# Attention scores of a fused layer: q and k in two fp32r halves instead of three bf16 parts, heads of even and odd number in different halves of the partitions

**Profiler page.** One profiled execution on the slowest core, in us unless ns is written; L12 is line 12 of the kernel. 1 busy time (PEld: TensorE's weight loads), 2 busy tenths in 40 slices (PEclk: granted clock), 3 DMA queues, 4 the chain that ended last, 5 costly groups with the idle time before them and its releaser, 6 DMA issues. The chain is left out here.

```text
span 1228.0 us, 25330 instructions
## 1 busy us (share of the span) xinstructions
PE 1055.1 (86%) x8340; PEld 790.4 (64%) x8340; DVE 780.7 (64%) x1796; ACT 733.7 (60%) x1500; POOL 577.1 (47%) x675
## 2 busy tenths in 40 slices
PE   4788829888888888888898762999999999999996
PEld 3667714344444444444444341999999999999996
DVE  4666527666677777777777552666666666666663
ACT  4565604555565555555555521877777777777774
POOL 2565612332244544444545555344555555555552
PEclk9899957999999999999999955999999999999998
DMA  5586799787877777888773711699999999999993
GB/s 168 169 234 184 203 163 124 95 101 105 122 113 109 108 113 105 114 110 123 113 107 111 250 49 36 218 327 336 341 328 339 337 325 340 335 330 338 333 334 70
DMA packets 212640, 241.31 MB, mean 197 GB/s; under 512 B 53006, under 2 KB 187613, under 8 KB 212547
## 3 DMA queue, kind: packets, MB, share of 16 engines
q1 hardware_dynamic: 195810, 222.05, 72.9%
q0 software_dynamic: 15552, 17.30, 7.6%
q10 hardware_dynamic: 1188, 0.85, 0.2%
HBM read 197.70 MB, written 41.68 MB: 195 GB/s over the span
## 5 line engine op out<-in xcount | busy, mean ns | idle before, releaser
L1006 ACT ACTIVATE pt<-ps 128x512 f32<-128x512 f32 (+1 forms) x352 | 193.2, 563 | 217.4 <-PE ps L869 199.9
L1282 POOL DMA_INDIRECT out_rows<-yg,tab x64 | 155.0, 2422 | 209.2 <-DMA out_rows<-yg,tab 183.6
L1316 PE MATMUL ps<-xgT,w_sb 128*128 128x128 f32 x2048 | 240.5, 276 | 0.0
L1316 PEld LDWEIGHTS ps<-xgT,w_sb 128*128 128x128 f32 x2048 | 235.0, 193 | 0.1
L1072 DVE CUSTOM_DVE_ANT_0 masked_scores<-ps,tri 128x384 bf16<-128x384 f32 (+1 forms) x256 | 155.2, 620 | 83.9 <-PE ps L824 76.4
L1400 DVE TENSOR_TENSOR w_lo<-w_sb,w_hi 128x2048 fp32r<-128x2048 f32 x64 | 146.7, 2293 | 61.0 <-ACT w_hi L1365 61.0
L1365 ACT CAST w_hi<-w_sb 128x2048 fp32r<-128x2048 f32 x64 | 121.5, 1899 | 88.1 <-PE ps L1333 87.9
L824 PE MATMUL ps<-qk 96*128 96x384 bf16 (+3 forms) x512 | 144.6, 315 | 26.8 <-DMA gb_sb<-bias_parts 20.8
L743 POOL TENSOR_SCALAR_AFFINE_SELECT pt<-pt 128x512 f32<-128x512 f32 x128 | 80.8, 643 | 183.9 <-ACT pt L1006 183.7
L1370 ACT ACTIVATE hT<-ps,b1T 128x128 f32<-128x128 f32 x512 | 146.4, 369 | 9.5 <-PE ps L1316 3.8
L1331 PE MATMUL ps<-w_hi,h_hi 128*128 128x256 f32 x512 | 151.3, 296 | 0.0
(11 more groups left out here) (157 smaller groups left out, 1815.4 us busy)
## 6 DMA issues: line engine op xcount, KB each, us to landing
w_sb<-in_L_ffn_w SPq DMA_DIRECT2D x128, 1024.0 KB
qk_parts<-parts SPq DMA_DIRECT2D x96, 192.0 KB, 2.9
qk<-qk_parts SPq DMA_DIRECT2D x32, 576.0 KB
qk<-qk_parts SPq DMA_DIRECT2D x96, 128.0 KB
qk<-qk_parts SPq DMA_DIRECT2D x96, 64.0 KB
x_sb<-in_x SPq DMA_DIRECT2D x8, 512.0 KB, 4.9
v_rows<-va SPq DMA_DIRECT2D x8, 512.0 KB, 3.6
vs<-v_rows SPq DMA_DIRECT2D x32, 128.0 KB, 8.2
```

What stands on the lines that cost most here:

```text
L1006: act.activation(dst, src, ACT.Exp).then_inc(b_exp, 1)
L1282: pool.indirect_dma_start(out=out, out_offset=bass.IndirectOffsetOnAxis(ap=tab[:, a.s - 1, 0:1].bitcast(U32), axis=0), in_=yg[:, a.u], in_ ...
L1316: mm = pe.matmul(ps[:, 2 + 2 * (a.u % 2) + n // 4, (n % 4) * P:(n % 4 + 1) * P], w1_sb[:, a.u, c, n * P:(n + 1) * P], xgT[:, a.u % 2, c, : ...
```

**Old kernel.**

| | before |
|---|---|
| median of 3 runs (lowest, highest) | 1232.65 us (1231.84, 1235.18) |
| the profiled execution | 1229.78 us |
| its span | 1228.0 us |
| PE, PEld busy | 1055.1, 790.4 us |
| DVE, ACT, POOL busy | 780.7, 733.7, 577.1 us |
| 100 to 140 us (`project`): PE, DVE, ACT, POOL busy; clock; DMA | 33.10, 24.94, 25.70, 27.41 of 40 us; 0.91; 174 GB/s |
| 155 to 170 us (between the stages): PE busy; clock at the end | 0.00 us; 0.50 |
| 175 to 200 us (start of `attend`): clock; DMA | 0.50; 132 to 164 GB/s |
| 400 to 500 us (`attend`): PE, PEld, DVE, ACT, POOL busy; clock | 87.02, 46.24, 76.78, 56.55, 49.42 of 100 us; 1.00 |
| 740 to 1228 us (`experts`): PE, PEld busy; clock | 455.53, 439.26 of 488 us; 0.97 |

**Computes.**

```python
scale = np.float32(1.0 / np.sqrt(D))
q = _heads(x @ Wq + bq)
k = _heads(x @ Wk + bk)
v = _heads(x @ Wv + bv)
att = jnp.einsum('bhqd,bhkd->bhqk', q, k) * scale
att = jnp.where(causal[None, None], att, -jnp.inf)
y = jnp.einsum('bhqk,bhkd->bhqd', jax.nn.softmax(att, axis=-1), v)
qc = _heads(x @ Wcq + bcq)
kc = _heads(cross_input @ Wck + bck)
vc = _heads(cross_input @ Wcv + bcv)
attc = jnp.einsum('bhqd,bhkd->bhqk', qc, kc) * scale
y = y + jnp.einsum('bhqk,bhkd->bhqd', jax.nn.softmax(attc, axis=-1), vc)
...
x = x + attention(layernorm(x))          # y @ Wp + bp
x = x + experts(layernorm(x))            # top 3 of 64, hidden 1024, gelu
```

**Patch.**

`project` writes two fp32r halves (the rounded value and the rest) instead of three bf16 parts: ACT's cast of the second part and POOL's subtraction for the third are gone, and DVE writes its difference straight into the second half. POOL's preparations for `attend` are no longer tied to the chunks. In `attend` the contraction has 3 x 16 rows and three of maxima. Even heads lie on partitions 0 to 50, odd ones on 64 to 114. A of number k takes the heads of parity k, B of number k those of the other parity. The causal mask of the first two query tiles is one wide matmul ahead of the scores of two heads. The numbers of A and of B per unit go from 13 to 14. The cross scores by key become one matmul of 128 rows for two heads. POOL writes the slot table behind the masks of the first two key blocks instead of ahead of them. The maxima go out in two transfers of fp32 rows.

```diff
-KQ = 6 * D
+HALF = P // 2
+Q_ROWS, CQ_ROWS, K_ROWS = range(3)
+KQ = 3 * D
...
-NA, NB, NO = 13, 13, NT + 1
+NA, NB, NO = 14, 14, NT + 1
...
-    qk_d = dram("qk_parts", [B, U, 3, G, D, PARTS, S], BF16)
-    ck_d = dram("ck_parts", [H, D, PARTS, B * SC], BF16)
+    qk_d = dram("qk_halves", [B, U, 3, G, D, 2, S], F32)
+    ck_d = dram("ck_halves", [H, D, 2, B * SC], F32)
...
-            def third_part(g, kind):
-                pool.wait_ge(second_ready, g + 1)
-                pool.tensor_tensor(parts[:, g % RING, part(kind, 2)], rest[:, g % RING], parts[:, g % RING, part(kind, 1)],
-                                   ALU.subtract).then_inc(parts_ready, 1)
...
-                    wait(pe, rest_ready, g - 3)
+                    wait(pe, parts_ready, g - 3)
...
-            def second_part(g, kind):
-                act.wait_ge(rest_ready, g + 1)
-                act.copy(parts[:, g % RING, part(kind, 1)], rest[:, g % RING]).then_inc(second_ready, 1)
...
-                dve.scalar_tensor_tensor(out=rest[:, g % RING], in0=ps[:, BANKS[g % 4], :], scalar=scaled[:, BIAS[kind], oc:oc + 1],
-                                         in1=parts[:, g % RING, part(kind, 0)], op0=ALU.add, op1=ALU.subtract).then_inc(rest_ready, 1)
+                dve.scalar_tensor_tensor(out=parts[:, g % RING, part(kind, 1)], in0=ps[:, BANKS[g % 4], :],
+                                         scalar=scaled[:, BIAS[kind], oc:oc + 1], in1=parts[:, g % RING, part(kind, 0)].bitcast(F32),
+                                         op0=ALU.add, op1=ALU.subtract).then_inc(parts_ready, 1)
...
+        def rows(parity, count):
+            return slice(parity * HALF, parity * HALF + count)
...
-                src, dst = qk_d[a.b, a.u], qk[:, a.u]
-                R = PARTS * D
-                sp.dma_start(dst[0:R].rearrange("p w g n -> p (w g) n"),
-                             src.rearrange("w g d i n -> (d i) (w g) n")).then_inc(qk_in[a.u], 16)
-                for i, (qi, ki) in enumerate(((0, 1), (1, 2), (0, 2))):
-                    rows = slice(R + i * D, R + (i + 1) * D)
-                    sp.dma_start(dst[rows, Q:K].rearrange("p w g n -> p (w g) n"),
-                                 src[Q:K, :, :, qi].rearrange("w g d n -> d (w g) n")).then_inc(qk_in[a.u], 16)
-                    sp.dma_start(dst[rows, K], src[K, :, :, ki].rearrange("g d n -> d g n")).then_inc(qk_in[a.u], 16)
+                for p in range(2):
+                    src = qk_d[a.b, a.u].rearrange("w (x p) d i n -> p w x d i n", p=2)[p]
+                    at = p * HALF
+                    sp.dma_start(qk[at:at + 2 * D, a.u].rearrange("p w x n -> p (w x) n").bitcast(F32),
+                                 src.rearrange("w x d i n -> (d i) (w x) n")).then_inc(qk_in[a.u], 16)
+                    sp.dma_start(qk[at + 2 * D:at + 3 * D, a.u, Q:K].rearrange("p w x n -> p (w x) n").bitcast(F32),
+                                 src[Q:K, :, :, 0].rearrange("w x d n -> d (w x) n")).then_inc(qk_in[a.u], 16)
+                    sp.dma_start(qk[at + 2 * D:at + 3 * D, a.u, K].bitcast(F32),
+                                 src[K, :, :, 1].rearrange("x d n -> d x n")).then_inc(qk_in[a.u], 16)
...
-                if a.back(LAG + 5).exists:
-                    scatter(a.back(LAG + 5))
                 if b.exists:
                     mask(b, 0)
                     mask(b, 1)
+                if a.back(LAG + 5).exists:
+                    scatter(a.back(LAG + 5))
...
-                if k < 11:
-                    t = 0 if k < 1 else 1 if k < 3 else 2 if k < 7 else 3
-                    first, count = ((0, 4), (0, 2), (2, 2), *((h, 1) for h in range(4)), *((h, 1) for h in range(4)))[k]
+                at = rows(k % 2, KQ)
+                if k < 12:
+                    t = k // 2 if k < 4 else k // 4 + 1
+                    pairs = range(2) if t < 2 else (k % 4 // 2,)
                     w = P * (t + 1)
-                    for i in range(count):
-                        h = first + i
-                        mm = pe.matmul(ps[:, bank, i * w:(i + 1) * w], qk[0:KQ, a.u, Q, h, t * P:(t + 1) * P], qk[0:KQ, a.u, K, h, 0:w],
-                                       start=True, stop=(t > 1))
-                        if t < 2:
-                            mm = pe.matmul(ps[:, bank, i * w + t * P:(i + 1) * w], identb[:], maskb[:], start=False, stop=True)
+                    if t < 2:
+                        pe.matmul(ps[:, bank, 0:2 * w].rearrange("p (x n) -> p x n", x=2), identb[:], maskb[:, :, 2 * P - w:],
+                                  start=True, stop=False)
+                    for i, x in enumerate(pairs):
+                        mm = pe.matmul(ps[:, bank, i * w:(i + 1) * w], qk[at, a.u, Q, x, t * P:(t + 1) * P], qk[at, a.u, K, x, 0:w],
+                                       start=(t > 1), stop=(t > 1 or i == 1))
                 else:
-                    for i in range(2):
-                        t = 2 * (k - 11) + i
-                        for h in range(G):
-                            at = (i * G + h) * SC
-                            mm = pe.matmul(ps[:, bank, at:at + SC], qk[0:KQ, a.u, CQ, h, t * P:(t + 1) * P],
-                                           cks[0:KQ, a.b % 2, a.u * G + h, :], start=True, stop=True)
+                    for x in range(2):
+                        for t in range(NT):
+                            col = (x * NT + t) * SC
+                            mm = pe.matmul(ps[:, bank, col:col + SC], qk[at, a.u, CQ, x, t * P:(t + 1) * P],
+                                           cks[at, a.b % 2, 2 * a.u + x, k % 2, :], start=True, stop=True)
...
+                at = rows((k + 1) % 2, KM)
                 if k >= FIRST[4]:
-                    r = k - FIRST[4]
-                    for i in range(2):
-                        h = 2 * r + i
-                        mm = pe.matmul(ps[i * SC:(i + 1) * SC, bank, :], cks[0:KM, a.b % 2, a.u * G + h, :], qk[0:KM, a.u, CQ, h, :],
-                                       start=True, stop=True)
+                    x = k - FIRST[4]
+                    mm = pe.matmul(ps[:, bank, :], cks[:, a.b % 2, 2 * a.u + x].rearrange("p y n -> p (y n)"), qk[:, a.u, CQ, x, :],
+                                   start=True, stop=True)
                 else:
                     j = 0 if k < FIRST[1] else 1 if k < FIRST[2] else 2 if k < FIRST[3] else 3
-                    count = (1, 1, 2, 4)[j]
-                    for i in range(count):
-                        h = (k - FIRST[j]) * count + i
-                        mm = pe.matmul(ps[:, bank, i * WID[j]:(i + 1) * WID[j]], qk[0:KM, a.u, K, h, j * P:(j + 1) * P],
-                                       qk[0:KM, a.u, Q, h, j * P:S], start=True, stop=True)
+                    for i, x in enumerate((k % 4 // 2,) if j < 2 else range(2)):
+                        mm = pe.matmul(ps[:, bank, i * WID[j]:(i + 1) * WID[j]], qk[at, a.u, K, x, j * P:(j + 1) * P],
+                                       qk[at, a.u, Q, x, j * P:S], start=True, stop=True)
```

More of the change, by code:

```diff
@@ L115, in sb @@
                 return first.enter_context(nc.sbuf_tensor(name, shape, dt))
-            qk = sb("qk", [P, U, 3, G, S], BF16)
-            cks = sb("cks", [P, 2, H, SC], BF16)
+            qk = sb("qk", [P, U, 3, G // 2, S], F32R)
+            cks = sb("cks", [P, 2, H // 2, 2, SC], F32R)
             vs = sb("vs", [P, U, NT, 2, D, G], F32)
             cvs = sb("cvs", [P, 2, 2, U, 2, D, 2], F32)
-            maskb = sb("maskb", [P, P], BF16)
+            maskb = sb("maskb", [P, 2, 2 * P], BF16)
             tri = sb("tri", [P, S], F32)
@@ L180, in project @@
         power = sb("power", [P, NT], F32)
-        rest = sb("rest", [P, RING, S], F32)
-        parts = sb("parts", [P, RING, PARTS, S], BF16)
+        parts = sb("parts", [P, RING, 2, S], F32R)
         va = sb("va", [P, NT, C], F32)
@@ L195, in project @@
         cT_psum, cT_ready, xT_psum, x_first, x_split = (sem(n) for n in ("cT_psum", "cT_ready", "xT_psum", "x_first", "x_split"))
-        chunk_psum, first_ready, rest_ready, second_ready, parts_ready = (
-            sem(n) for n in ("chunk_psum", "first", "rest", "second", "parts"))
+        chunk_psum, first_ready, parts_ready = (sem(n) for n in ("chunk_psum", "first", "parts"))
         parts_out = [sem(f"parts_out{r}") for r in range(RING)]
@@ L215, in part @@
         def part(kind, i):
-            return PARTS - 1 - i if kind in (K, CK) else i
+            return 1 - i if kind in (K, CK) else i
         @blk.sync
@@ L236, in store_groups @@
                     sp.dma_start(qk_d[b, HALVES * oc + i, (0, 2, 1)[kind]].rearrange("g d i n -> (g d) (i n)"),
-                                 parts[i * G * D:(i + 1) * G * D, g % RING].rearrange("p i n -> p (i n)")).then_inc(parts_out[g % RING], 16)
+                                 parts[i * G * D:(i + 1) * G * D, g % RING].rearrange("p i n -> p (i n)").bitcast(F32)
+                                 ).then_inc(parts_out[g % RING], 16)
```

(107 more changed lines are left out.)

12 lines of the change are left out of this document (4 added, 8 removed).

**Outcome.** Change in run time: +23.8%.

| | before | after |
|---|---|---|
| median of 10 runs (lowest, highest) | 1232.44 us (1227.05, 1291.47) | 1528.58 us (1514.67, 1548.17) |
| the profiled execution's span | 1228.0 us | 1533.7 us |
| `project`: start to the first score matmul | 175.15 us | 153.22 us |
| `attend`: to the end of the routing's last matmuls | 564.8 us | 892.2 us |
| `experts`: the rest | 488.1 us | 488.2 us |

The ratio is 1.238, with a 95% interval of 1.2335 to 1.2429; it is taken over the runs in the chip's faster state alone, so it differs a little from that of the medians. The stages are read from the timelines of the two traces: `project` gives back 21.9 us, `attend` loses 327.4, `experts` doesn't move, and the sum, +305.6, is that of the spans to 0.1 us. A step is the distance between two projections of attention outputs on PE.

What follows compares the result with a forecast made beforehand. The prediction took PE to set the attention stage's pace, busy 87 of 100 us. From 1233 us it took 5 for attention, 8 for projection work and 5 for the tail and first loads: 1215 us, range 1180 to 1262.

Steps and rivals of the forecast that it cites:

- the term for the attention stage: Attention stage: a step of about 14.6 us, some 34 full ones, changes by about 0 to -0.4 us; -5 us over the stage.
- the strongest way to slower: Attention: A and B seldom ready together, don't overlap; step grows 1.6 us, 50 in all, less 13: 1270 us; slower 0.29.
- The pairs: Attention: A and B of one number run side by side in disjoint partition halves, saving 1.5 to 2.2 us a step.
- The 64-column cross scores: Attention: 16 matmuls of 64 columns by query, fp32r starts up to 0.12 us apart; up to 1.4 us more a step.
- The step's length: Attention: one step was taken to last about 14.6 us, with some 34 full ones in the stage.
- The step's change: Attention: PE's losses on cross scores, 128-column scores and wide mask against the pairs' saving; about 0 to -0.4 us a step.
- The projection: Projection stage: 8 us back from less POOL and ACT work, and some 5 us behind the last chunk.
- the tail: Behind the projection's last chunk: the POOL tail and smaller DMA packets of the first loads give some 5 us.
- the work: Projection: 58 us less POOL and 31 us less ACT work give 8 us, held down by more q and k bytes.

**Why the prediction was wrong.**

It forecast 1215 us (1180 to 1262) and a faster kernel; the measured time is 1528.58 us.

**Main cause: TensorE ran at 1.2 GHz for about three quarters of the attention stage.** At 300 to 600 us the granted clock was 1.00 before and 0.60 after (0.94 and 0.63 over the whole stage), and PE, which sets the pace of the stage, was busy 90% of it. What took the clock down is that the new score matmuls stand in 48 and 51 rows instead of 96 and 99, together with their being fp32r. Three runs show it. The kernel before, in bf16 and with nothing changed but the rows of its score matmuls, 96 and 99 cut to 48, fell to a clock of 0.50 and took 1607.2 us. The changed kernel with the same fp32r operands read over all 128 rows had the clock at 1.00 and took 1284.4 us; its attention stage was 637.2 us instead of 892.2, so 255.0 of the 327.4 us lost there hang on the rows and the halves. And the changed kernel with bf16 operands in the same rows and halves held a clock of 0.98 at 300 to 600 us and took 647.2 us for the stage. In the changed kernel, then, few rows and fp32r act together, and taking away either brings back most of the time. Few rows in one half lose the clock without fp32r too, as the first of the three runs shows. What it is in fp32r that counts, its weight loads that stand between the matmuls or its moving side, is argued and not shown, since the bf16 run changed both.

**The step that failed** is the term for the attention stage, -5 us; the stage lost 327.4. That term took the clock of 1.00 as given and counted every instruction at the full clock, and so did the strongest way to slower (1270 us). No term stood for the clock, so the range could not hold the time. The profile before did show that PE was at either of two levels: 0.50 after the gap between the stages. It didn't show that rows matter, and nothing in it could have given the size.

By the Trainium skill, "TensorE: Matmul & The Clock Gate", Part 1, "What's actually happening", the gate follows how busy PE has been of late. The runs agree only if busy isn't read as the profile's busy share: with 48 rows PE was busy 97.93 us of 100 and stayed at 0.50, with 96 it was busy 87.02 us and stayed at 1.00.

**The pairs.** The prediction counted on two score matmuls in different halves of the partitions running at once and saving 1.5 to 2.2 us a step, and named their failure to overlap as the strongest danger. They do overlap: both of a pair start at 631.46 us. But at the full clock the gain over bf16 one after the other was small. Score matmuls that follow each other (512 columns and twice 256) took 0.34 us against 0.45; a pair of 384 columns took 0.37 us against 0.43 ahead of a bias matmul of three rows, and 0.36 against 0.33 ahead of a full-height transpose. Where a pair meets a full-height matmul, the next weight load starts only with its own matmul, while over 128 rows it starts ahead of it (503.16 us for a matmul at 503.33), and the loads in fp32r are the longer ones, 0.18 us against 0.10. Nor would a full clock and short loads have been enough: with bf16 operands in the same halves the step took 17.1 us where the clock was full, against 16.3 before, with PE busy 79 us of 100 instead of 87. What the pairs saved became waiting, and the prediction priced the saving as if it all reached the step. It put PE's idle time down to DVE; the trace of before has matmuls waiting 7.3 us of 100 for POOL's masks and 4.3 with no wait that the profile shows. Against fp32r one after the other in one half the pairs do gain: with both parities in the same half the stage took 1049.6 us, 157.4 us more. The same page of the Trainium skill, "Why this matters for your kernels", has matmuls in different row groups run at once, with starts at most 4 ns apart; the trace agrees as far as its rows resolve it (0.00 to 0.01 us).

**The 64-column cross scores.** This term was right: up to 1.4 us more a step was forecast. Eight of them took 1.07 us instead of 0.41 at the full clock, 1.3 us a step for both groups. With the scores over 128 rows, putting only these in bf16 made the stage 28.7 us shorter. By the Trainium skill's "Weight-path perf modes" on that page, fast weight load is on only for types other than FP32. The page doesn't name fp32r; the trace fits its being left out too, with 0.11 us from start to start in fp32r and 0.03 in bf16.

**The step's length** was read as 14.6 us; the distance of two equal instructions is 16.3 us. The step's change was added up as 0 to -0.4 us; its own terms, 1.8 us more and 1.5 to 2.2 less, give +0.3 to -0.4. Both moved little.

**The projection** was forecast at 13 us back and gave 21.9. TensorE's last product ended 21.5 us sooner, and the gap behind it stayed at 20 to 21 us, so the 5 us counted for the tail did not come and the 8 us for the work were too few. At 100 to 140 us ACT was busy 13.84 us instead of 25.70, and the DMAs moved 282 GB/s instead of 174, so the third more bytes held nothing up that shows. A part is the clock: between 18 us and the last product it was 0.92 before and 1.00 after, and that is worth up to 11 us (an estimate: 136 us at 0.92 are 21.8 us at half the clock).

**Not tried:** few rows in one half and bf16 in the changed kernel, which would tell what the second half adds; and the place of POOL's slot table writes alone. PE waited for POOL's masks 26.4 us in the whole stage, so little can lie there. Of the 43.7 us that the attention stage still loses with 128 rows and bf16 cross scores, the shares of the longer fp32r loads ahead of the other scores, of the mask's wider matmuls and of 14 rounds instead of 13 weren't taken apart.

**What to carry to other kernels.**

Before a contraction is made shorter, look at the granted clock: a matmul with fewer rows costs the same columns, but in a stage made of such matmuls the clock fell to half, and PE then paid double for everything, the full-height matmuls too (the four of an output projection 2.07 us instead of 1.13). In a stage that PE bounds, ask for every dtype what its weight load costs when the moving side is short or the array changes between parts, and price it from rows with the same column count. When pairs are to run side by side, compare the pair with what the old form took for both up to the same next instruction, not with the new form one after the other, and ask what else the step would wait for once they are shorter.

**What was not expected of the hardware.**

- The clock doesn't come back by PE being busy: 97.93 us of 100 at 0.50 with 48 rows of bf16. Between 64 and 72 rows the kernel goes from 1598.9 to 1260.3 us.
- Cutting only the scores by query to 48 rows, those by key at 99, on the real data, gave 0.50 for long stretches and 1.00 in others (mean 0.60 at 300 to 600 us; steps of 17.6 and of 29.1 us), so one kernel can hold both levels in the same code.
- In the changed kernel the level changes within a step: 1.00 at 626 to 639 us, with PE busy 10.58 of 13.00 us, and 0.50 at 640 to 653 us, with PE busy all of 13.00. It fell between the first eight cross scores of that step (1.07 us) and the second eight (1.91 us).
- The mixed case: rows of 48 and 51 in bf16, two at once in different halves, held 0.98, and in fp32r 0.60, at 300 to 600 us.
- A matmul of 384 columns in fp32r in one half of the array, alone at the end of the stage, took 0.38 us to the next start at the full clock, as long as a pair at once (0.37 us):

```profile
970.62 0.44 PE L863 MATMUL ps<-qk 51*128 51x384 f32 x1
971.00 0.20 PE L930 MATMUL ps<-gb_sb,one 3*128 3x64 bf16 x1
```
